# Turning k and q of the first pair a step sooner, and a second copy of gelu's output

## The diff under test

In attention, k and q of the first pair ("HEAD") are turned at the end of the step before, behind the last shifted job; k and q of the second pair come between the maxima. The fourth score of a slot is issued behind the weighing of the slot before. ScalarE copies the sums ahead of a slot's exps, not among them. The jobs are spread over 0.94 of the step in both attentions. In the mixture ScalarE, behind each gelu, copies its output into hid_t, where a token's 64 features lie together; first_down reads its weights there, and the buffers apart and yt move into hid.

```diff
-            PREP = [("k", 0), ("q", 0), ("k", 1), ("q", 1)]
-            PREP += [("max", 0, t, g) for t in range(TPB) for g in range(2)]
-            PREP += [("max", 1, t, g) for t in range(2) for g in range(2)]
-            PREP += [("shifted", 0)]
-            PREP += [("max", 1, t, g) for t in range(2, TPB) for g in range(2)]
-            PREP += [("shifted", 1)]
+            SPREAD = 0.94
+            MAX = [[("max", pair, t, g) for t in range(TPB) for g in range(2)] for pair in range(2)]
+            HEAD = [("k", 0), ("q", 0)]
+            BODY = MAX[0][:6] + [("k", 1)] + MAX[0][6:10] + [("q", 1)] + MAX[0][10:]
+            BODY += MAX[1][:4] + [("shifted", 0)] + MAX[1][4:]
...
-                    jobs = PREP[:-1] + [("y", 0)] + PREP[-1:]
+                    jobs = BODY + [("y", 0)]
...
-                        by_place[next(k for k, e in enumerate(ends) if e > at)].append(job)
+                        by_place[min(2 * NS - 2, next(k for k, e in enumerate(ends) if e > at))].append(job)
                         spent += columns(job)
+                    by_place[2 * NS - 2] += HEAD[:1] * ahead + [("shifted", 1)]
+                    by_place[2 * NS - 1] += HEAD[1:] * ahead
...
+            for place, jobs in enumerate(step_jobs(False, True, True, False)):
+                for job in jobs:
+                    if job[0] == "max" and job[3] == 0 and place % 2 == 0:
+                        _, pair, t, _ = job
+                        at, other = BODY.index(job), BODY.index(("max", pair, t, 1))
+                        BODY[at], BODY[other] = BODY[other], BODY[at]
...
                 pool.wait_ge(k_built, i)
+                if i >= 2:
+                    nc.gpsimd.memset(q_stack[par][:, :, :, :, 0:2], 0.0).then_inc(link, 1)
...
-                pe.wait_ge(unit_done, jobs_before(i))
+                pe.wait_ge(unit_done, shifted_done(i, 0))
                 for slot in range(NS):
                     scores_of(pe, i, par, slot, first, (0, 1))
                     jobs_at(2 * slot)
-                    scores_of(pe, i, par, slot, first, (2, 3))
+                    if slot == 0:
+                        pe.wait_ge(unit_done, shifted_done(i, 1))
+                    scores_of(pe, i, par, slot, first, (2,))
                     if slot:
                         weigh(pe, i, par, slot - 1, first)
                     elif not first:
                         weigh(pe, i - 1, 1 - par, NS - 1, False)
+                    scores_of(pe, i, par, slot, first, (3,))
                     jobs_at(2 * slot + 1)
...
                 for slot in range(NS):
                     qh, kb, off = SLOTS[slot]
+                    if slot == 1 and not first:
+                        copy_sums(act, i - 1, 1)
+                    if slot == HALF0 + 1:
+                        copy_sums(act, i, 0, first, not prep)
...
-                        if slot == 1 and g == 1 and not first:
-                            copy_sums(act, i - 1, 1)
-                        if slot == HALF0 + 1 and g == 1:
-                            copy_sums(act, i, 0, first, not prep)
...
-            apart = tok[:, 4 * UP:8 * UP].rearrange("p (m l c) k i -> p m l c (k i)", m=2, c=2)
+            hid_t = tok[:].rearrange("p n k i -> p n (k i)")
+            late_use = hid[:].rearrange("p q t -> p (q t)")
+            apart = late_use[:, 0:8 * BANK].rearrange("p (m l c o) -> p m l c o", m=2, l=UP, c=2)
...
+                            pe.wait_ge(turned, NU)
...
-                                ins = nc.tensor.matmul(b[rows, l * F1:(l + 1) * F1], hid[rows, :, tp],
+                                ins = nc.tensor.matmul(b[rows, l * F1:(l + 1) * F1], hid_t[rows, tp, :],
                                                        fa_dn[rows, tp].rearrange("p k o -> p (k o)"), start=True, stop=True)
...
                         nc.scalar.activation(hid[:, :, UP * j:UP * (j + 1)], pre(j), ACT.Gelu).then_inc(gelu_done, 1)
+                        act.wait_ge(gelu_done, j + 1)
+                        copy(hid_t[:, UP * j:UP * (j + 1), :],
+                             hid[:, :, UP * j:UP * (j + 1)].rearrange("p q t -> p t q")).then_inc(turned, 1)
...
                 self.layernorm_pool(pool, s)
-                pool.wait_ge(gelu_done, NU)
+                pool.wait_ge(filled, number[("fetch_down", 0, 0)] + 1)
+                pool.wait_ge(turned, NU)
                 nc.gpsimd.memset(apart, 0.0).then_inc(zeroed, 1)
```

More of the change, by code:

```diff
@@ L512, in attention @@
             BURST = 8
-            SPREAD = 0.94 if causal else 0.98
-            PREP = [("k", 0), ("q", 0), ("k", 1), ("q", 1)]
-            PREP += [("max", 0, t, g) for t in range(TPB) for g in range(2)]
-            PREP += [("max", 1, t, g) for t in range(2) for g in range(2)]
-            PREP += [("shifted", 0)]
-            PREP += [("max", 1, t, g) for t in range(2, TPB) for g in range(2)]
-            PREP += [("shifted", 1)]
-            NPREP = len(PREP)
+            SPREAD = 0.94
[3 more added lines that the diff above has]
+            BODY += MAX[1][:4] + [("shifted", 0)] + MAX[1][4:]
+            NPREP = len(HEAD + BODY) + 1
+            FIRST_MAX = lambda pair: next(job for job in BODY if job[:2] == ("max", pair))
+            LAST_MAX = lambda pair: next(job for job in reversed(BODY) if job[:2] == ("max", pair))
             JOBS = NPREP + 2
@@ L529, in columns, with step_jobs @@
                         "y": 500}.get(job[0], 80 + SEQ // 2)
-            def step_jobs(first, prep, last):
+            def step_jobs(first, prep, ahead, last):
                 by_place = [[] for _ in range(2 * NS + 1)]
                 if prep:
-                    jobs = PREP[:-1] + [("y", 0)] + PREP[-1:]
+                    jobs = BODY + [("y", 0)]
                     whole = sum(map(columns, jobs))
@@ L556, in step_jobs @@
                 return by_place
+            for place, jobs in enumerate(step_jobs(False, True, True, False)):
[4 more added lines that the diff above has]
+                        BODY[at], BODY[other] = BODY[other], BODY[at]
             def jobs_before(i):
-                return NPREP if type(i) is int and i == 0 else JOBS * i + NPREP - 1
+                if type(i) is int and i in (0, QUADS - 1):
+                    return JOBS if i == 0 else JOBS * i + JOBS - 3
+                return JOBS * i + JOBS - 1
             def job_parity(i):
-                return NPREP % 2 if type(i) is int and i == 0 else (NPREP - 1) % 2
+                return 0 if type(i) is int and i == 0 else 1
             assert JOBS % 2 == 0
@@ L571, in same_bank_before, with shifted_done @@
                 return next(UNITS - v for v in range(UNITS - 1, -1, -1) if v % 3 == u) + u
-            flat = [job for jobs in step_jobs(False, True, False) for job in jobs]
+            PROLOGUE = HEAD + BODY + [("shifted", 1)]
+            flat = [job for jobs in step_jobs(False, True, True, False) for job in jobs]
             Y1_AT, Y0_AT = flat.index(("y", 1)), flat.index(("y", 0))
+            S0_AT, S1_AT = flat.index(("shifted", 0)), flat.index(("shifted", 1))
+            assert len(flat) == JOBS and len(PROLOGUE) == NPREP and flat[0] == FIRST_MAX(0)
+            def shifted_done(i, pair):
+                if type(i) is int and i == 0:
+                    return PROLOGUE.index(("shifted", pair)) + 1
+                after = JOBS - (S1_AT if pair else S0_AT) - 1
+                return jobs_before(i) - (after - 2 + pair if type(i) is int and i == QUADS - 1 else after)
+            assert S1_AT == JOBS - 2 and flat[S1_AT - 1] == ("k", 0)
             def quad_summed(eng, i):
@@ L590, in build @@
                 if i >= 2:
-                    pool.wait_ge(unit_filled, JOBS * i - 2 * JOBS + NPREP)
+                    pool.wait_ge(unit_filled, NPREP if i == 2 else JOBS * (i - 2) + S1_AT)
                 n = self.build_stack(pool, nc.gpsimd, k_stack[par], qkv[:, i, :, HD:2 * HD], rest, True, link, links, k_built)
                 pool.wait_ge(k_built, i)
+                if i >= 2:
+                    nc.gpsimd.memset(q_stack[par][:, :, :, :, 0:2], 0.0).then_inc(link, 1)
+                    n += 1
+                    pool.wait_ge(link, links + n)
                 n += self.build_stack(pool, nc.gpsimd, q_stack[par], qkv[:, i, :, 0:HD], rest, False, link, links + n,
@@ L699, in unit_job @@
                     _, pair, t, g = job
-                    if t == 0 and g == 0:
-                        pe.wait_ge(unit_done, number - max_since[pair])
+                    if job == FIRST_MAX(pair):
+                        pe.wait_ge(unit_done, number - (since_prologue if prologue else since)[pair])
                     rows = slice(64 * g, 64 * g + STACK_USED)
@@ L715, in unit_job, with walk, pe_step @@
                 ins.then_inc(unit_filled, 1)
-            max_since = {p: PREP.index(("max", p, 0, 0)) - PREP.index(("q", p)) - 1 for p in range(2)}
-            def walk(i, first, prep, last):
```

(66 more changed lines are left out.)

## The computation

```python
x = x + attn_a(layernorm(x), ...)            # 16 heads of 8, no mask
x = x + ffn(layernorm(x), ...)
x = x + attn_b(layernorm(x), ...)            # 16 heads of 8, causal mask
x = x + ffn(layernorm(x), ...)

# attention: softmax(q k^T * scale) v, for each head
# ffn: two layers, each with two of 64 experts per token (1024 features in and out, 4096 between)
def kmoe(x_flat, W_router, A, B, scale, bias, ...):
    vals, idx = jax.lax.top_k(x_flat @ W_router.T, 2)
    probs = jax.nn.softmax(vals, axis=-1)
    Y = jnp.einsum('nkoi,nij,nkpj->nkop', A[idx], xs, B[idx])
    out = jnp.einsum('nkop,nk->nop', Y, probs).reshape(-1, d_out1 * d_out2)
    return out * scale + bias
h = gelu(kmoe(x, W_up, A_up, B_up, ...));  y = kmoe(h, W_down, A_down, B_down, ...)
```

## Where the time went without the edit

| | us |
|---|---|
| time before, median of 3 | 1211.19 |
| lowest, highest | 1210.61, 1217.27 |
| the profiled execution's own time | 1218.25 |
| its span | 1216.5 |
| PE busy | 1012.1 (83%) |
| DVE busy | 747.3 (61%) |
| ACT busy | 572.5 (47%) |
| POOL busy | 230.9 (19%) |

### One profiled run, no edit

How to read it: one execution, slowest core, us unless ns; L and a number is a source line. 1 busy time by engine, 2 the same in 40 slices (tenths; PEclk the granted TensorE clock), 3 DMA queues, 4 the chain that set the end, 5 groups by cost and what they waited for, 6 DMA issues and landing times. The chain is left out here.

```text
span 1216.5 us, 32949 instructions
## 1 busy us (share of the span) xinstructions
PE 1012.1 (83%) x13656; PEld 528.5 (43%) x13656; DVE 747.3 (61%) x1428; ACT 572.5 (47%) x1077; POOL 230.9 (19%) x370
## 2 busy tenths in 40 slices
PE   6888888888888887878999888888888888659998
PEld 4412222222222222368888623333333332449887
DVE  5688787878878781332433686578777780432433
ACT  2106666766666678454321004455565657234311
POOL 5501244260720000100100432202222000100100
PEclk9759999999999999999999957779999999899998
DMA  7100000000000000000000370000000000000000
GB/s 175 36 0 2 1 10 10 1 9 0 9 1 0 0 0 1 1 4 4 3 2 3 118 91 1 5 6 9 10 10 2 10 9 10 10 4 5 3 11 28
DMA packets 77768, 18.74 MB, mean 15 GB/s; under 512 B 67712, under 2 KB 76928, under 8 KB 77248
## 3 DMA queue, kind: packets, MB, share of 16 engines
q1 hardware_dynamic: 76320, 16.39, 7.3%
q10 hardware_dynamic: 1312, 0.43, 0.1%
HBM read 9.48 MB, written 5.24 MB: 12 GB/s over the span
## 5 line engine op out<-in xcount | busy, mean ns | idle before, releaser
L795 ACT ACTIVATE probs<-score 128x512 f32<-128x512 f32 (+3 forms) x896 | 436.6, 553 | 352.6 <-PE score L643 218.3
L825 DVE TENSOR_REDUCE mx<-unit 128x1 f32<-128x1024 f32 x256 | 301.1, 1219 | 35.0 <-PE unit L707 34.5
L707 PE MATMUL unit<-kt,qt_max 56*128 56x512 bf16 (+3 forms) x896 | 252.3, 394 | 66.9 <-DVE mx L821 28.9
L643 PE MATMUL score<-qt,kt 56*128 56x512 bf16 (+3 forms) x896 | 271.8, 371 | 29.1 <-ACT probs L795 23.8
L670 PE MATMUL weighted<-probs,v_aug 128*32 128x512 f32 (+3 forms) x1792 | 227.2, 579 | 11.0 <-ACT ysum L785 7.1
L821 DVE CUSTOM_DVE_ANT_0 masked<-unit,late 128x128 bf16<-128x128 f32 (+7 forms) x256 | 183.7, 755 | 42.1 <-PE unit L707 39.7
L707 PEld LDWEIGHTS unit<-kt,qt_max 56*128 56x128 bf16 x896 | 54.1, 96 | 288.5 <-DVE mx L825 127.4
L643 PEld LDWEIGHTS score<-qt,kt 56*128 56x128 bf16 x896 | 71.2, 94 | 144.2 <-ACT probs L795 108.3
L600 POOL COPY v_aug<-qkv 128x256 f32<-128x256 f32 x14 | 5.6, 402 | 400.7 <-PE weighted L670 400.7
L670 PEld LDWEIGHTS weighted<-probs,v_aug 128*32 128x32 f32 x1792 | 36.8, 109 | 62.6 <-issue 40.8
L1098 PE MATMUL pair<-fa,hid 64*64 64x64 f32 x1024 | 59.8, 278 | 2.8 <-DVE fb L1187 2.8
(11 more groups left out here) (180 smaller groups left out, 1292.4 us busy)
## 6 DMA issues: line engine op xcount, KB each, us to landing
scratch_qkv<-rows SPq DMA_DIRECT2D x8, 384.0 KB, 3.5
qkv<-scratch_qkv SPq DMA_DIRECT2D x32, 96.0 KB, 3.1
x<-in_L_attn_a_x SPq DMA_DIRECT2D x4, 256.0 KB, 4.9
wd<-in_L_ffn_W_down SPq DMA_DIRECT2D x1, 1024.0 KB, 8.2
router_dn<-router_dn SPq DMA_DIRECT2D x1, 1024.0 KB, 6.7
scratch_y<-y SPq DMA_DIRECT2D x8, 128.0 KB, 4.5
yrows<-scratch_y SPq DMA_DIRECT2D x8, 128.0 KB, 2.2
out<-x SPq DMA_DIRECT2D x8, 128.0 KB, 1.9
```

The costliest lines, as they stand in the source:

```text
L643: ins = nc.tensor.matmul(score[u % 3][:, off:BANK], kt[par][rows, g // 2, kb * P:kb * P + P], qt[par][rows, g // 2, qh * BANK + off:(qh + ...
L707: ins = nc.tensor.matmul(ubuf[:, h:end], qt_max[rows, pair, t * P:t * P + P], kt[par_prep][rows, pair, h:end], start=True, stop=True)
L795: nc.scalar.activation(probs[:, u % NP, off:BANK], score[u % 3][:, off:BANK], ACT.Exp, scale=scale).then_inc(probs_ready, 1)
L825: nc.vector.reduce_max(mx[:, pair, t, g:g + 1], ubuf[:, 0:width], AXX).then_inc(unit_done, 1)
```

## Timing with the edit

The edit saved 3.8% of the run time.

| | before | after |
|---|---|---|
| median, us | 1211.21 (4 runs, 1210.61 to 1217.27) | 1168.74 (4 runs, 1155.73 to 1170.03) |
| profiled execution, us | 1218.25 | 1170.03 |
| its span, us | 1216.5 | 1168.1 |
| PE busy, us | 1012.1 | 1001.9 |
| DVE busy, us | 747.3 | 747.8 |

The ratio is 0.9624, with a 95% interval of 0.9555 to 0.9692: about 42 us faster. Of the four executions after, the quickest (1155.73 us) had a mean clock of 0.933, the other three 0.911 to 0.917; the profiled one is the slowest.

A forecast was written before the change was run, and what follows sets the result against it. TensorE was taken to bound both changed places. From 1211 us, 25.6 us for the mixtures and 7 us for both attentions were subtracted, giving about 1179 us, range 1162 to 1196.

The forecast's parts named there:

- The strided weights cost 25.6 us: Mixture's first down step: contiguous weights bring its matmuls from 59.8 to 34.2 us, 25.6 us less over both mixtures.
- The copies on ScalarE are hidden, at 1.06 us each: Mixture's up stage: 16 ScalarE copies, about 1.06 us each; ScalarE's 3.2 us a group hides behind TensorE's 4.2 us.
- The clearing of apart ends behind the fetch: Mixture: the clearing, now waiting for the down tables' fetch to begin, ends behind that fetch; no size given.
- VectorE gets no less work, so only 7 us are counted for both attentions: Both attentions: VectorE, busy 45 of 55 us, keeps its work, so ended TensorE waits count for only 7 us.
- The loss feared, 2 us a step for k and q packed behind shifted: Attention: k0, q0 packed at step's end cost TensorE about 2 us in each of 14 steps, 28 us: about 1214 us.
- A gain in the second attention too: Second attention: shares the 7 us gain counted over both attentions; no separate size given.

## Afterwards

### Why the prediction was right, and where its sum was off

The kernel became 42 us faster (1211.2 to 1168.7 us), where 32 were forecast, inside the range. That it stayed there is in part luck: the sum counted 7 us for both attentions, the first alone gave 33.1, and the second took back 7.3 that nobody had forecast; by an estimate, without that loss the time would have been 1168.7 - 7.3 = 1161.4 us, just below the range of 1162 to 1196. The main cause is that TensorE waits less in the first attention: that stage fell from 416.8 to 383.7 us, its busy time on TensorE staying at 350 and 347 us. The second cause is the mixture's first down step: the two mixtures became 24.7 us shorter. The second attention's loss went with a lower granted clock (0.88 before, 0.83 after).

*The strided weights cost 25.6 us: right.* The first down step's matmuls went from 59.8 to 32.9 us, the weight load from 201 to 135 ns, and the two mixtures became 24.7 us shorter; with the mixture's change alone they became 23.6 us shorter. The Trainium skill, "SBUF — State Buffer", in the section "Door 1: The DMA port swizzle (why `[64,N]` ≈ `[32,N]`)", says that SBUF is read in lines of 16 bytes and that each access that moves to a new line pays. The trace agrees: neighbours 512 bytes apart cost 201 ns a load, contiguous ones 135.

*The copies on ScalarE are hidden, at 1.06 us each: mis-sized, and not hidden.* They read with the same 512 bytes between neighbours and take 1.99 us. TensorE's side was mis-sized too: two products were added up to 4.2 us a group, but before the change groups followed each other 3.73 us apart. With the eviction (1.0 us) and the gelu (1.05 us) ScalarE is full, and a group takes 3.88 us instead of 3.73. From the first eviction to the last gelu the up stage of the first mixture grew from 29.3 us (556.44 to 585.76) to 32.0 us (525.47 to 557.47). The price was read from a group whose shape was the same but whose access was not. So the first mixture's up stage gave back 2.7 of the gain.

*The clearing of apart ends behind the fetch: right.* It takes 3.5 us on GpSimd. In the first mixture it runs at 572.0 us, well ahead of the first down step's beginning at 586.6, and no wait of TensorE for it shows.

*VectorE gets no less work, so only 7 us are counted for both attentions: this step failed.* VectorE does 306 us of work in the first attention before and 305 after, and the stage became 33 us shorter all the same: it was not the bound. TensorE stood still in turn for exp, for the sums, for the shifted q and for the maxima, and each wait that ended was time gained. In five whole steps the waits listed fell from 38.5 to 17.2 us, by 21.3, and the steps from 264.8 to 241.7 us, by 23.1. The waits for exp, the shifted q and the sums had been read from the trace; discounting their sum because VectorE was busy 45 of 55 us was the error. Undoing one part at a time in the changed kernel showed the shares: without the split of the fourth score five steps take 256.4 us, without the early copy of the sums 251.3 us, with the old order and spread of the jobs (k and q of both pairs at the step's start) 251.2 us. These losses (14.7, 9.6 and 9.5 us) add to more than the whole 23.1 us, and the waits show why: one that is left or comes back can be longer than it was. Without the split the changed kernel waits 14.8 us for exp, where the kernel before waited 8.0; with nothing but the split in the attention of before, the wait for the sums grew from 6.0 to 9.4 us.

*The loss feared, 2 us a step for k and q packed behind shifted: it did not come.* No wait of that kind is among TensorE's in the first attention after the change, and with the new order and spread five steps are 9.5 us shorter than with the old.

*A gain in the second attention too: not there.* At a clock of 1.00, steps took 36.87 us before, 37.41 us with split and early sums in the old order, and 36.82 us in the new order without the split; with all of the change the quickest took 36.97 and 37.13 us at 0.95, and none ran at 1.00. The waits that the change ends were small there: in the trace before, from 735 us to the end of the stage, TensorE waited 5.5 us for exp, 1.4 for the shifted q and 0.6 for the sums. Within one kernel the steps follow the granted clock: after the change they took 36.97 us at 0.95 and 42.08 at 0.80. Between kernels the clock goes with the order of the jobs: the four traces with the new order have 0.77 to 0.84 in this stage, the four with the old 0.88 to 0.93. The lengths follow it less closely: on one chip the stage took 337.0 us in the new order at 0.84 and 336.1 us in the old at 0.89. Each trace is one execution, and which part of the change lowers the clock, if one does, stays open.

### What to carry to other kernels

Price the end of a wait by its row on the bounding engine, and discount it only where another engine's busy share says that it has no room: VectorE, busy for 215.9 of 264.8 us in five steps, did the same work in 241.7 us. Small waits of one engine are removed best together, since one that stays can grow when its neighbours go. When a layout is turned for one reader, the engine that turns it pays the stride once: price that copy from a row with the same access, not only the same shape.

### What the runs showed of the hardware that was not expected

Two operations of one size on ScalarE took unlike times: 1024 elements in each partition took 1.05 us for the gelu, which reads neighbours, and 1.99 us for a plain copy from SBUF with 512 bytes between the elements read. That the stride is the cause is argued from the like case on TensorE (201 and 135 ns a weight load); no run copied the same elements without it.

In these traces TensorE's granted clock fell behind short pauses, and it stayed low although the engine was busy again. A kernel that had nothing but the split of the fourth score in its first attention went into the last step there, which has no maxima to compute, like this (length, busy time of PE, PEld, DVE, ACT and POOL, granted clock, DMA share and rate):

```profile
441.00:450.00 9.00, 8.34 (x54) 2.36 (x52) 8.54 (x8) 6.85 (x15) 0.00 (x0) 1.00 0.00 0
450.00:460.00 10.00, 6.80 (x45) 1.70 (x44) 2.11 (x6) 5.86 (x12) 0.00 (x0) 0.96 0.01 2
460.00:520.00 60.00, 53.62 (x187) 8.46 (x186) 1.65 (x6) 30.72 (x59) 1.45 (x2) 0.50 0.00 0
```

TensorE was busy for 6.8 of 10 us, then the clock was at its lower level, 1.2 GHz (0.50), for 60 us in which TensorE was busy for 53.6. That is not more work: 187 matmuls in these 60 us, where the 9 us ahead had 54. In the second attention after the change the falls are shorter:

```profile
866.00:868.00 2.00, 0.96 (x9) 0.53 (x10) 1.77 (x12) 1.06 (x3) 0.00 (x0) 1.00 0.00 0
868.00:870.00 2.00, 2.00 (x18) 0.47 (x14) 1.22 (x5) 1.18 (x3) 0.00 (x0) 0.72 0.00 0
870.00:882.00 12.00, 11.52 (x57) 2.98 (x54) 6.84 (x17) 5.16 (x9) 0.00 (x0) 0.50 0.00 0
```

Ahead of this fall TensorE was busy for 0.96 of 2 us. Steps of the same kernel take 36.97 us at 0.95 or 42.08 us at 0.80:

```profile
776.65:813.62 36.97, 31.90 (x315) 14.30 (x313) 28.69 (x78) 22.39 (x51) 8.41 (x20) 0.95 0.07 8
...
850.75:892.83 42.08, 37.66 (x314) 14.91 (x312) 28.90 (x78) 22.39 (x51) 8.40 (x20) 0.80 0.06 7
```

The Trainium skill, "TensorE: Matmul & The Clock Gate", in the section "A second HAM failure mode: psum-queue depth-cycling", tells of a kernel whose short idle times between groups of matmuls made the clock go up and down. The rows here agree. How far executions of one program lie apart, and that the longer ones have the lower clock, shows in the kernel of the first rows: it took 1182.7 us at a mean clock of 0.935, 1198.2 at 0.919, 1214.4 at 0.896 and 1216.5 at 0.894.
